# A gated recurrence: every step in the issue order of step 1, with a step's projection products in one place

### What does this kernel compute?

```python
def step(h, xs):
    xzt, xrt, xht = xs
    z = jax.nn.sigmoid(xzt + h @ U_z + vz)
    r = jax.nn.sigmoid(xrt + h @ U_r + vr)
    hh = jnp.tanh(xht + r * h @ U + vh)
    h_new = (1.0 - z) * h + z * hh
    return (h_new, h_new)
...
# B=128, T=64, E=256; vz, vr, vh = cond @ C + b; xz, xr, xh = x @ W; result x + all h
```

### What does the change do?

On TensorE, r's sums with h_lo now come first in every step and rh_hi's product second; the products of q_guess for r's estimate come behind rh_lo's product; all projection products of a step stand in one place, ahead of u_lo's product with rh_hi. On ScalarE, exact r comes ahead of hh_guess, and the estimate of r behind exact hh. On VectorE, the rh scan comes ahead of q_guess, minus_s ahead of h_hi, and the next rh_hi behind the row scan.

```diff
...
 
         def h_hi_count(t):
 
-            return {0: 1, 1: 4}.get(t, 3 * t)
-
-        def minus_s_count(t):
             return 3 * t + 1
 
         def h_count(t):
...
                 todo, products = FILLERS.get(t, (0, []))
 
                 if t > 1:
+                    first_weights(u_hi, R)
+                    pe.wait_ge(h_lo_ready, t)
+                    times_u(t, R, u_hi, h_lo, last=True, loaded=True).then_inc(r_summed, 1)
                     pe.wait_ge(terms_ready, terms_count(t - 1))
                 first_weights(u_hi, H)
                 pe.wait_ge(rh_hi_ready, t)
                 times_u_framed(t, H, u_hi, "rh_hi", short_last=True, loaded=True).then_inc(hh_guess_summed, 1)
                 if t > 1:
-                    first_weights(u_hi, R)
-                    pe.wait_ge(h_lo_ready, t)
-                    times_u(t, R, u_hi, h_lo, last=True, loaded=True).then_inc(r_summed, 1)
-
                     pe.wait_ge(q_and_z_guess_ready, q_and_z_guess_count(t - 1))
                     times_u_h_lo(t, Z).then_inc(z_summed, 1)
-                project(todo, products[:2])
+                project(todo, products)
                 if t > T - CHUNK:
 
                     zeros(FREE_LAST)
...
                     pe.wait_ge(r_guess_seeded, 1)
                 pe.wait_ge(s_guess_ready, t)
                 times_u_guess(t + 1, "s_guess")
-                if t > 1:
-                    estimate_r_with_q(t)
-
                 pe.wait_ge(z_ready, t + 1)
                 first_weights(u_hi, H)
                 pe.wait_ge(rh_lo_ready, t)
                 times_u(t, H, u_hi, rh_lo, last=True, loaded=True).then_inc(hh_summed, 1)
-                if t == 1:
-                    estimate_r_with_q(t)
+                estimate_r_with_q(t)
 
                 first_weights(u_hi, Z)
                 pe.wait_ge(h_made, h_hi_count(t))
...
                     pe.wait_ge(r_guess_seeded, min(1 + (t + 2) // GROUP, T // GROUP))
                 times_u_framed(t + 1, R, u_hi, "h_hi")
                 times_u_framed(t + 1, R, u_lo, "h_hi")
-                project(todo, products[2:])
 
             t = T - 1
+            first_weights(u_hi, R)
+            pe.wait_ge(h_lo_ready, t)
+            times_u(t, R, u_hi, h_lo, last=True, loaded=True).then_inc(r_summed, 1)
             pe.wait_ge(terms_ready, terms_count(t - 1))
             first_weights(u_hi, H)
             pe.wait_ge(rh_hi_ready, t)
             times_u_framed(t, H, u_hi, "rh_hi", loaded=True)
-            first_weights(u_hi, R)
-            pe.wait_ge(h_lo_ready, t)
-            times_u(t, R, u_hi, h_lo, last=True, loaded=True).then_inc(r_summed, 1)
             times_u_h_lo(t, Z).then_inc(z_summed, 1)
             times_u_framed(t, H, u_lo, "rh_hi")
             first_weights(u_hi, H)
...
 
             for t in range(T):
                 c, at = divmod(t, CHUNK)
-                if 1 < t < T - 1:
-                    estimate_hh(t)
                 if t == 1:
                     take_z(t)
                 if t:
 
                     act.wait_ge(r_summed, t)
                     nc.scalar.activation(r, sums(t, R), ACT.Sigmoid, scale=back_r).then_inc(rh_terms_ready, 1)
+                if 0 < t < T - 1:
+                    estimate_hh(t)
                 if t > 1:
                     take_z(t)
                 if t == 1:
-                    estimate_hh(1)
                     seed_guess(0, skip=2)
                 if 0 < t < T - 1:
                     act.wait_ge(z_ready, t + 1)
                     nc.scalar.activation(z_state, z[:], ACT.Identity, scale=STATE).then_inc(z_state_ready, 1)
                 if t % GROUP == GROUP - 2 and t + GROUP < T:
                     seed_guess(t // GROUP + 1)
-                if 1 < t < T - 1:
-                    estimate_r(t)
 
                 act.wait_ge(hh_summed, t + 1)
                 nc.scalar.activation(hh, sums(t, H), ACT.Tanh, scale=back_h).then_inc(terms_ready, 1)
-                if t == 1:
+                if 0 < t < T - 1:
                     estimate_r(t)
                 if t == 0:
                     take_x_hi(1)
...
                     dve.wait_ge(z_ready, t + 1)
                     guessed_s(z[:], t).then_inc(s_guess_ready, 1)
                     kept(minus_s[:], z[:], t).then_inc(h_made, 1)
-                    low_of_rh(t)
                 else:
                     dve.wait_ge(h_made, h_count(t - 1))
                     guessed_s(z_guess[:], t).then_inc(s_guess_ready, 1)
+                low_of_rh(t)
                 dve.wait_ge(hh_guess_ready, t)
                 z_times(q_guess, hh_guess[:], z[:] if t == 1 else z_guess[:]).then_inc(q_guess_ready, 1)
                 if t > 1:
-                    low_of_rh(t)
-
+                    dve.wait_ge(z_ready, t + 1)
+                    kept(minus_s[:], z[:], t).then_inc(h_made, 1)
                 dve.wait_ge(q_guess_ready, t)
                 combine(h_hi, q_guess, s_guess, ALU.add).then_inc(h_made, 1)
-                if t > 1:
-                    dve.wait_ge(z_ready, t + 1)
-                    kept(minus_s[:], z[:], t).then_inc(h_made, 1)
 
                 if t not in MERGED:
                     output(slice(pending, t)).then_inc(y_ready, 1)
                     pending = t
 
-                dve.wait_ge(h_made, minus_s_count(t))
+                dve.wait_ge(h_made, h_hi_count(t))
                 combine(s_less_hi, minus_s[:], h_hi, ALU.subtract, scale=-1.0).then_inc(terms_ready, 1)
-                if t > 1:
-                    first_of_rh(t + 1)
 
                 dve.wait_ge(terms_ready, terms_count(t))
                 scan(scanned.rearrange("p kb two -> p (kb two)"), factors[:], terms[:]).then_inc(h_lo_ready, 1)
-                if t == 1:
-                    first_of_rh(t + 1)
+                first_of_rh(t + 1)
                 combine(q[:], z_state, hh, ALU.mult).then_inc(q_and_z_guess_ready, 1)
                 if t in X_LO_PIECES:
                     if X_LO_PIECES[t] % CHUNK == 0:
```

### Where does the old version spend its time?

How to read it: one execution, slowest core, us unless ns; L and a number is a source line. 1 busy time by engine, 2 the same in 40 slices (tenths; PEclk the granted TensorE clock), 3 DMA queues, 4 the chain that set the end, 5 groups by cost and what they waited for, 6 DMA issues and landing times.

```text
span 128.6 us, 7318 instructions; the slowest of 8 cores (127.5 to 128.6 us)
## 1 busy us (share of the span) xinstructions
PE 122.1 (95%) x2980; PEld 109.2 (85%) x2980; DVE 115.1 (90%) x800; ACT 92.4 (72%) x487; POOL 3.1 (2%) x10
## 2 busy tenths in 40 slices
PE   7949999999999999999999999999999999999991
PEld 2437999999999999999999899999999888888880
DVE  0348989999999999999999999999999999999993
ACT  3008668897767888897777888967767777778761
POOL 8100000000000000000000000000000000000000
PEclk9999999999999999999999999999999999999998
DMA  4899600000000020000000010000000020000001
GB/s 121 148 303 289 206 5 3 8 5 0 5 5 3 5 85 7 3 8 5 0 5 5 23 66 8 0 5 5 3 5 5 0 87 5 5 5 5 36 30 26
DMA packets 2769, 4.95 MB, mean 39 GB/s; under 512 B 560, under 2 KB 688, under 8 KB 2736
## 3 DMA queue, kind: packets, MB, share of 16 engines
q1 hardware_dynamic: 2736, 4.49, 11.9%
HBM read 3.43 MB, written 1.06 MB: 35 GB/s over the span
## 4 chain that ended last, share of the span: by engine, by line
PE 64%; DVE 25%; DMA 5%; ACT 2%; issue 1%; SPq 1%; ACTq 0%
PE pre L431 19%; PE pre L384 17%; PE pre L356 12%; PE pre L370 5%; DVE frames L789 5%; DMA u_raw<-u 5%; DVE row L795 4%; PE hh_ps L409 4%; PE pre L397 4%; DVE rh_row L795 3%; PE r_ps L409 3%; DVE h_wide L789 2%; DVE frames L807 2%; DVE terms L789 2%; DVE minus_s L811 1%
## 5 line engine op out<-in xcount | busy, mean ns | idle before, releaser
L384 PE MATMUL pre<-frames,u_lo 128*128 128x48 f16 x693 | 43.6, 183 | 0.0
L384 PE MATMUL pre<-frames,u_hi 128*128 128x16 f16 (+1 forms) x631 | 41.1, 181 | 0.0
L384 PEld LDWEIGHTS pre<-frames,u_lo 128*128 128x128 f16 x693 | 31.0, 96 | 2.0
L384 PEld LDWEIGHTS pre<-frames,u_hi 128*128 128x128 f16 x631 | 29.2, 96 | 0.5
L352 PEld LDWEIGHTS <-u_hi 128*128 128x128 f16 x250 | 23.9, 96 | 0.7
L356 PE MATMUL pre<-frames,u_hi 128*128 128x48 f16 x125 | 23.1, 185 | 0.0
L583 ACT ACTIVATE hh_guess<-pre 128x32 f32<-128x32 f32 x62 | 12.3, 198 | 9.3 <-PE pre L384 7.0
L795 DVE TENSOR_TENSOR_SCAN rh_row<-h_wide,rh_terms 128x64 f16<-128x64 f32 x63 | 18.4, 292 | 0.1
L795 DVE TENSOR_TENSOR_SCAN row<-factors,terms 128x64 f16<-128x64 f32 x62 | 18.1, 291 | 0.3
L672 ACT ACTIVATE factors<-z 128x32 f32<-128x32 f32 x62 | 14.5, 234 | 1.9
L397 PE MATMUL pre<-row,u_hi 128*128 128x48 f16 (+1 forms) x252 | 15.4, 179 | 0.0
(11 more groups left out here) (81 smaller groups left out, 295.1 us busy)
## 6 DMA issues: line engine op xcount, KB each, us to landing
x_sb<-x_t SPq DMA_DIRECT2D x4, 256.0 KB, 8.0
u_raw<-u SPq DMA_DIRECT2D x3, 256.0 KB, 3.0
w_raw<-w SPq DMA_DIRECT2D x3, 256.0 KB, 7.8
out<-y_sb SPq DMA_DIRECT2D x3, 256.0 KB, 3.1
c_raw<-c SPq DMA_DIRECT2D x2, 256.0 KB, 7.7
c_z_row<-c_z SPq DMA_DIRECT2D x1, 275.0 KB, 6.3
out<-y_sb SPq DMA_DIRECT2D x1, 192.0 KB, 1.9
out<-y_sb SPq DMA_DIRECT2D x1, 48.0 KB, 1.5
```

What stands on the lines that cost most here:

```text
L384: mm = nc.tensor.matmul(out_wide, weights[:, g, k, m * P:(m + 1) * P], framed[name][:, k, part], start=False, stop=False, skip_group_check ...
```

### How long did it take before?

| | |
|---|---|
| time, median of 3 | 131.98 us (130.78 to 132.09) |
| the profiled execution's own time | 130.36 us |
| its span | 128.6 us (cores 127.5 to 128.6, granted clock 0.995 to 1.000) |
| TensorE matmuls | 122.1 us busy, 95%, 2980 |
| VectorE | 115.1 us busy, 90%, 800 |
| ScalarE | 92.4 us busy, 72%, 487 |
| one scan on VectorE (L795), row and rh | 291 and 292 ns |
| one activation of r, hh, hh_guess (L664, L679, L583) | 201, 201, 198 ns |
| ScalarE idle ahead of hh_guess (L583) | 9.3 us in 62 |
| projection product (L431), x_hi with w_hi | 324 ns each, 12.1 us in 48 |

### What was expected?

The prediction took the exact chain from row scan to row scan, 1.72 us a step without slack, to bound the kernel. 131.98 us plus 18 x 0.15 = 2.7 us for third products gave 134.7 us, between 132.5 and 137.0.

### Did it help?

Run time went up by 1.8%.

The changed kernel takes 133.93 us (median of 4 runs, 133.19 to 134.15) beside 131.38 us of the kernel before on the same terms (130.74 to 132.09): ratio 1.0185, interval 1.0134 to 1.0236. It is slower by about 2.4 us.

A forecast was written before the change was run, and what follows sets the result against it.

The forecast's parts named there:

- The chain leaves no slack, so no step gets shorter: Exact chain from row scan to row scan, 1.72 us a step: left as it is, so no step can become shorter.
- As many small products ahead of rh_lo's in both orders, so a step with two projection products still fits: TensorE ahead of rh_lo's product: four products come ahead, four go behind; two-product steps should fit to within some 0.03 us.
- Third product: TensorE ahead of rh_lo's product: third projection product delays the exact chain by about 0.15 us in 18 steps, 2.7 us.
- Narrow places on VectorE and ScalarE, "some tenths or nothing": VectorE's h_hi 0.2 us later and ScalarE's seeding copies starting just ahead of exact r: may add some tenths, or nothing.
- The rival, more free time ahead of rh_lo's product than counted and so no loss: TensorE ahead of rh_lo's product: third product hidden, time stays at 132.0 us; chance of within 1% was 0.2.
- The start of the forecast, 131.98 us: Time of the kernel before, to which the forecast added 2.7 us.

The follow-up runs named there:

- Steps with four products: Changed kernel with its 36 projection products dealt as four in steps 4, 8 and 12 of every 16, two in the others: 133.09 us, ratio 1.0175 to before.
- the five variants: Third product at step's end 132.36, old order with third product moved 132.49, four products in three steps of sixteen 133.09, third ahead of h_hi's 132.1, two everywhere 130.48 us.

### Why was the prediction right, and one term too large?

The main cause is the third projection product's place on TensorE. In 18 steps of the kernel three projection products (x with W) are dealt to a step, in the others two or none. Where a step has three, all now stand ahead of rh_lo's product, the small products of u_hi with the low part of r*h. The exact chain, from one row scan on VectorE to the next, waits for them, and they start 0.45 us after the start of their scan instead of 0.34. With the old order kept and this product alone moved, 61 steps took 106.82 us instead of 105.00, ratio 1.0130. With the whole change they took 107.07 us. With the whole change, but the third products left out, they took 105.19 us. Of the 2.07 us that the change adds between the first and the last row scan, 1.88 hang on the third products.

- **The chain leaves no slack, so no step gets shorter: right but for one step.** Steps with two products or none took 1.72 us before and after, to within 0.02 us, but for steps 2 and 4. The one that shrank is step 2 (1.90 to 1.72 us): before, the order changed there from one step to the next, and the prediction left that out.
- **As many small products ahead of rh_lo's in both orders, so a step with two projection products still fits: right.** From r's sums, counted in, up to rh_lo's product the traces have 20 small products in either order. With two projection products in every step, which leaves out 18 of them, the changed order took 105.19 us, 0.19 more than before.
- **Third product: mechanism right, size too large.** The forecast was that it delays the chain by half of the 0.33 us that two take, about 0.15 us, in 18 steps: 2.7 us. A product past the second holds TensorE for 0.13 us (two take 0.33 us, four 0.58), 0.02 us of that was free, and the first of the 18 steps paid nothing: from the first exact hh to the first row scan it is 3.31 us before and 3.32 after. That gives 17 x 0.11 = 1.9 us. Steps with four products, 1.95 to 1.96 us, show that the loss grows with the product's time.
- **Narrow places on VectorE and ScalarE, "some tenths or nothing": right in sum.** The changed order cost 0.08 us in step 4, where an output of four steps' states (0.28 us instead of 0.18) stands ahead of s_less_hi, and 0.08 us in each of steps 17 and 33, where ScalarE's seeding copy, now 0.2 us later, ends just ahead of the first projection product. The 0.18 us of step 2 offset most of it, and a few ns in many other steps make up the rest of the 0.19 us.
- **The rival, more free time ahead of rh_lo's product than counted and so no loss, did not occur:** the free time was 0.02 us.
- **The time** came out 2.4 us above before, by the ratio, where 2.7 were forecast. 2.07 us of it are in the steps, so what was forecast for the steps was 0.6 us too much, and it is luck that time from elsewhere hid part of that. (The start of the forecast, 131.98 us, also lay 0.6 us above the 131.38 us measured for the kernel before beside the changed one.) This rest lies ahead of the steps: in the profiled execution the first exact hh started at 16.64 us instead of 15.99 (median of cores), and on the slowest core at 18.13 us. That core's profile shows the loads of W 8.5 us on their way instead of 7.8, TensorE idle for 2.5 us up to 9.01 us, where the slowest core before was idle for 1.65, and then a granted clock of 0.63 from 9.9 to 13.2 us. The setup has the same instructions, and with the five variants the first exact hh came at 16.0 to 16.2 us, so this part is not put down to the change. It was more than one odd execution, though: in all four of the changed kernel the cores' median span was 130.7 to 131.0 us, beside 128.0 to 128.4 in all of the kernel before for which the cores' spans are on record, which is some 0.5 us more than the steps account for. Its cause stays open.

What the prediction did not see is that the old place of the third product would not be free either. A lone projection product takes 0.21 us. The waits can be read from two timelines, of a step before (core 3) and one after (core 6). Groups of four small products behind one another start 0.10 us apart, so a group of four keeps TensorE for 0.10 us. Before, the rows are the last group of h_hi's products, rh_hi's four products (61.26) and the first of r's sums (61.47).

```profile
61.01 0.26 PE L384 MATMUL pre<-frames,u_lo 128*128 128x48 f16 x4
...
61.26 0.18 PE L356 MATMUL pre<-frames,u_hi 128*128 128x48 f16 x1
61.28 0.22 PE L384 MATMUL pre<-frames,u_hi 128*128 128x48 f16 x3
...
61.47 0.17 PE L356 MATMUL pre<-row,u_hi 128*128 128x16 f16 x1
```

After, they are q_guess's products (65.16), the first of h_hi's (65.37), the last group of h_hi's (65.67) and the first of r's sums (65.92).

```profile
65.16 0.25 PE L406 MATMUL r_ps<-frames,u_hi 128*128 128x48 f16 x4
...
65.37 0.18 PE L353 MATMUL pre<-frames,u_hi 128*128 128x48 f16 x1
...
65.67 0.26 PE L381 MATMUL pre<-frames,u_lo 128*128 128x48 f16 x4
...
65.92 0.17 PE L353 MATMUL pre<-row,u_hi 128*128 128x16 f16 x1
```

Before, two waits of TensorE came behind the third product at the end of the step, 0.15 us ahead of rh_hi's product (61.11 to 61.26) and 0.11 us ahead of r's sums (61.36 to 61.47), and rh_hi's product could be late without harm. In the new order h_hi is made 0.2 us later, since q_guess waits behind the scan of rh, and rh_hi's product stands behind r's sums. The same 0.26 us now lie 0.11 ahead of h_hi's products (65.26 to 65.37) and 0.15 ahead of r's sums (65.77 to 65.92), which are on the chain. With the new order kept and the product put back at the end of its step, the steps behind it grew by 0.07 us and the 61 steps took 106.32 us, still 1.3 more than before. With the new order kept and the product ahead of h_hi's products, where it can use both parts, most steps lost 0.01 to 0.02 us, but z_guess came 0.13 us later, and the steps behind ScalarE's copies lost 0.06 to 0.20: 106.09 us. So the order costs almost nothing with two products a step, but it takes away the place where a third was free. The shares of place and order don't add up: the new place alone cost 1.82 us, the new order with the product at the end 1.3 us, both together 2.07 us. Either way it is the free time of the old place that the product loses.

### What carries over to other kernels?

In a loop bound by a chain across engines, filler work is free only where the waits behind it, up to the next instruction that is on the chain, add up to its length. After a reordering, add them up again: 0.15 and 0.11 us behind a product of 0.21 us hid it, and 0.15 alone did not. Look also at what the filler makes late: where the waits of TensorE did hide it, z_guess came 0.13 us later, and a copy behind z_guess on ScalarE then ran into exact r and cost 0.07 us or more. Count the distance from one step of the chain to the next by kind of step: busy shares of 94 to 96% looked alike in kernels that differ by 2 us, and 17 steps longer by 0.11 us stand out at once.

### What did the runs show of the hardware?

A 128x256 f32 projection product holds TensorE for 0.21 us where it stands alone between f16 ones (64.83 to 65.04), 0.33 us as a pair, 0.45 us as three and 0.58 us as four, all at a granted clock of 1.00 (each from the start of the first to the start of the next small product). So the first costs about 0.20 us and each further one 0.13 us: putting them together saves some 0.08 us of TensorE's time for each one that is not alone. The change did have that gain, and it was worth nothing, because the saved time was not on the chain and the 0.13 us were.
